# Mixture-of-experts routing: a slot-to-token table and gathered rows instead of scattered rows

### What is the reference?

```python
x = x + _L1_ffn_ref(_layernorm(x, axis=-1), Wg, bg, W1, b1, W2, b2)

def _L1_ffn_ref(x, Wg, bg, W1, b1, W2, b2):        # d = 256, f = 1024, E = 8, TOP_K = 2
    gate_scores = jax.nn.softmax(x @ Wg + bg, axis=-1)
    topk_scores, topk_idx = jax.lax.top_k(gate_scores, TOP_K)
    topk_scores = topk_scores / (jnp.sum(topk_scores, axis=-1, keepdims=True) + 1e-08)
    onehot = jax.nn.one_hot(topk_idx, NUM_EXPERTS, dtype=x.dtype)
    combine_w = jnp.einsum('bsk,bske->bse', topk_scores, onehot)
    output = jnp.zeros_like(x)
    for e in range(NUM_EXPERTS):
        h = jax.nn.gelu(x @ W1[e] + b1[e])
        y = h @ W2[e] + b2[e]
        output = output + y * combine_w[..., e:e + 1]
    return output
```

### Which lines change?

`route` no longer moves the normalised rows to slots. SyncE stores them to HBM in the order of the tokens. The gate has its (padded) columns stationary and the tokens moving, then four transposes. Prefix sums over the tiles are made in four doubling steps. A table from slot to token is made on TensorE: for each of 32 groups of 128 choices, a one-hot of the slot's place in its tile times a one-hot of its tile, marked with the group's code and with the token's place. `experts` gathers the rows of a tile by that table with an indirect DMA, adds the second bias on VectorE, and holds the last sum, so that `combine` is gone. The constants and W2 are requested from `project_out` and `normalise` on. The zeroing of the slots (three DMAs during the first attention) is gone.

```diff
 def route(k, r, xn, scratch):
     # sync
-            sp.dma_start(wg_sb[:, :, :], wg.rearrange("(k p) n -> p k n", p=P)).then_inc(loaded, 16)
...
-            for e in range(E):
-                sp.dma_start(r.w2[:, e, :, :], w2[e].rearrange("(k p) n -> p k n", p=P)).then_inc(weights_in, 16)
+            for g in range(NG):
+                sp.dma_start(scratch.x[g * G:(g + 1) * G, :].rearrange("(t p) n -> p t n", p=P),
+                             xn[:, g * TPG:(g + 1) * TPG, :]).then_inc(xn_stored, 16)
+            sp.wait_ge(xn_stored, NG * 16)
     # gpsimd
-            for n in range(2 * NT):
-                choice, t = divmod(n, NT)
-                pool.indirect_dma_start(out=scratch.x[:, :], out_offset=bass.IndirectOffsetOnAxis(ap=r.slot[:, choice, t:t + 1], axis=0),
-                                        in_=xn[:, t, :], in_offset=None).then_inc(scattered, 16)
-            pool.wait_ge(scattered, 2 * NT * 16)
+            pool.wait_ge(hot_tiles, 1)
+            pool.tensor_tensor(marks[:, :, 0, :], hot_tile[:, :, :],
+                               codes[:, :].unsqueeze(2).to_broadcast([P, N, SLOT_TILES]), ALU.mult).then_inc(marks_done, 1)
     # tensor
-            for t in range(NT):
-                for kd in range(KD):
-                    last = pe.matmul(k.ps[:, 0, t * E:(t + 1) * E], k.xt[:, kd, t * P:(t + 1) * P], wg_sb[:, kd, :],
-                                     start=kd == 0, stop=kd == KD - 1)
+            for kd in range(KD):
+                for g in range(NG):
+                    last = pe.matmul(k.ps[GATES * g:GATES * (g + 1), 0, :], r.wg[:, kd, :], k.xt[:, kd, g * G:(g + 1) * G],
+                                     start=kd == 0, stop=kd == KD - 1, skip_group_check=True)
             last.then_inc(gated, 1)
+            pe.wait_ge(logits_copied, 1)
+            for j in range(TPG):
+                last = pe.transpose(k.ps[:, 1, j * P:(j + 1) * P], gates[:, j * P:(j + 1) * P], k.ident[:, :])
...
+            pe.wait_ge(marks_done, 1)
+            pe.wait_ge(lanes_done, 1)
+            for n in range(N):
+                pe.wait_ge(hot_lanes, n + 1)
+                last = pe.matmul(k.ps[:, 2, 0:2 * SLOT_TILES], hot_lane[:, n, :], marks[:, n, :, :].rearrange("p v s -> p (v s)"),
+                                 start=n == 0, stop=n == N - 1)
     # scalar
+            act.wait_ge(hot_tiles, 1)
+            act.activation(marks[:, :, 1, :], hot_tile[:, :, :], ACT.Copy, scale=r.idle[:, 0:1]).then_inc(lanes_done, 1)
     # vector
-            for t in range(NT):
-                step(dve.tensor_tensor(upto[:, t + 1, :], upto[:, t, :], total[:, t, :], ALU.add))
+            for s in range(4):
+                far = 1 << s
+                ins = dve.tensor_tensor(counts[:, s + 1, HEAD:, :], counts[:, s, HEAD:, :],
+                                        counts[:, s, HEAD - far:HEAD + NT - far, :], ALU.add)
...
+            dve.tensor_tensor(hot_tile[:, :, :], starts[:, 0:SLOT_TILES].unsqueeze(1).to_broadcast([P, N, SLOT_TILES]),
+                              start[:, :].unsqueeze(2).to_broadcast([P, N, SLOT_TILES]), ALU.is_equal).then_inc(hot_tiles, 1)
+            for n in range(N):
+                dve.tensor_scalar(hot_lane[:, n, :], iota_b[:, :], lane[:, n:n + 1], None, ALU.is_equal).then_inc(hot_lanes, 1)
...
+            dve.wait_ge(inverted, 1)
+            step(dve.tensor_copy(second[:, :], k.ps[:, 2, SLOT_TILES:2 * SLOT_TILES]))
+            step(dve.scalar_tensor_tensor(out=source[:, :], in0=k.ps[:, 2, 0:SLOT_TILES], scalar=float(P),
+                                          in1=second[:, :], op0=ALU.mult, op1=ALU.add))
+            step(dve.tensor_scalar(second[:, :], source[:, :], float(CODE * P + T), float(T), ALU.is_ge, ALU.mult))
+            step(dve.tensor_tensor(token[:, :], source[:, :], second[:, :], ALU.subtract))
+            own.did(dve.tensor_scalar(r.token[:, :], token[:, :], -float(CODE * P), 0.0, ALU.add, ALU.max))
+            own.did(dve.tensor_tensor(r.row[:, :], source[:, :], r.idle[:, :], ALU.max))
...
-            for t in range(NT):
-                dve.wait_ge(b2_ready, t + 1)
-                dve.tensor_tensor(k.x[:, t, :], k.x[:, t, :], k.ps[:, 5 + t % 2, 0:D], ALU.add).then_inc(b2_added, 1)

-def experts(k, r, scratch):
+def experts(k, r, scratch, spare, out):
     # gpsimd
+            def gather(n):
+                if n < SLOT_TILES:
+                    wait(pool, x_turned, n - 1)
+                    pool.indirect_dma_start(out=xs[:, n % 2, :], out_offset=None, in_=scratch.x[:, :],
+                                            in_offset=bass.IndirectOffsetOnAxis(ap=r.token[:, n:n + 1], axis=0)
+                                            ).then_inc(x_in[n % 2], 16)
+            for n in range(4):
+                gather(n)
+            for n in range(SLOT_TILES):
+                gather(n + 4)
                 pool.wait_ge(y_copied, n + 1)
-                pool.indirect_dma_start(out=scratch.y[:, :], out_offset=bass.IndirectOffsetOnAxis(ap=to[:, s:s + 1], axis=0),
-                                        in_=ys[:, s, :], in_offset=None).then_inc(y_out[s], 16)
-            bodies(pool, step)
+                pool.indirect_dma_start(out=scratch.y[:, :], out_offset=bass.IndirectOffsetOnAxis(ap=r.row[:, n:n + 1], axis=0),
+                                        in_=ys[:, n % 2, :], in_offset=None).then_inc(y_out[n % 2], 16)
     # vector
-                dve.tensor_copy(ys[:, s, :], k.ps[:, 6, s * D:(s + 1) * D]).then_inc(y_copied, 1)
+                dve.tensor_tensor(ys[:, s, :], k.ps[:, 6, s * D:(s + 1) * D], b2[:, s, :], ALU.add).then_inc(y_copied, 1)
+                if exists(i, s + 2):
+                    wait(dve, y_copied, n + 1)
+                    take_bias(s, e)
     # sync
+            for u in range(2):
+                sp.wait_ge(y_out[u], (NB + (u == 0)) * 16)
+            for n in range(2 * NG):
+                g, choice = divmod(n, 2)
+                wait(sp, added, (n - TPG + 1) * TPG)
+                first = SLOT_TILES * P + choice * T + g * G
+                sp.dma_start(rows[:, n % TPG, :, :], scratch.y[first:first + G, :].rearrange("(t p) n -> p t n", p=P)
+                             ).then_inc(y_in[n % TPG], 16)

 def program(nc, d, out):
+            project_out(k, w_o["x1o"], d["L1_xattn_bo"], attn, [r.small_in, r.w2_in[0]])
-            normalise(k, [], keep=attn)
-            route(k, r, attn, scratch, d["L1_ffn_Wg"], d["L1_ffn_bg"], d["L1_ffn_b1"], d["L1_ffn_W2"], d["L1_ffn_b2"])
-            experts(k, r, scratch)
-            combine(k, r, scratch, out)
+            normalise(k, [], keep=attn, ahead=[r.w2_in[1]])
+            route(k, r, attn, scratch)
+            experts(k, r, scratch, attn, out)
```

More of the change, by code:

```diff
@@ L39 @@
 SLOT_TILES = 2 * NT + E - 1
-SLOT = D + 2
-IOTA = 40
+IOTA = P
 LN_EPS = 1e-5
@@ L152, in load_tokens, with normalise @@
     k.stats_known = True
-def normalise(k, loads, keep=None, arriving=()):
+def normalise(k, loads, keep=None, arriving=(), ahead=()):
     nc = k.nc
@@ L180, in _ @@
                 sp.dma_start(dst, src).then_inc(loaded, 16)
+            for a in ahead:
+                a.start(sp)
             wait(sp, loaded, 16 * len(loads))
@@ L234, in _, with project_out @@
                 last.then_inc(turned, 1)
-def project_out(k, w, bias, attn):
+def project_out(k, w, bias, attn, ahead=()):
     nc = k.nc
@@ L252, in _ @@
                 sp.dma_start(bb[:, :], bias.partition_broadcast(P)).then_inc(bias_in, 16)
+            for arriving in ahead:
+                arriving.start(sp)
         @block.gpsimd
@@ L1844, in _, with route @@
                 weight(t)
-def route(k, r, xn, scratch, wg, bg, b1, w2, b2):
+def route(k, r, xn, scratch):
     nc = k.nc
     k.next_block()
[L1858 to L1864, removed]
-    with ExitStack() as c, nc.Block() as block:
[L1866 to L1872, removed]
+    own_sem, gated, logits_copied, logits_turned = k.sem("own"), k.sem("gated"), k.sem("logits_copied"), k.sem("logits_turned")
+    exp_ready, exp_done, constants, counts_zeroed = k.sem("exp_ready"), k.sem("exp_done"), k.sem("constants"), k.sem("counts_zeroed")
+    both_done, scanned, counted = k.sem("both_done"), k.sem("scanned"), k.sem("counted")
+    lanes_known, hot_tiles, marks_done, lanes_done = k.sem("lanes_known"), k.sem("hot_tiles"), k.sem("marks_done"), k.sem("lanes_done")
+    hot_lanes = k.sem("hot_lanes")
+    inverted, xn_stored = k.sem("inverted"), k.sem("xn_stored")
+    N = 2 * NT
+    HEAD = NT // 2
+    CODE = SLOT_TILES
+    GATES = 32
+    with ExitStack() as c, nc.Block() as block:
+        gates = k.xt[:, 0, 0:G]
         logit = k.sb(c, "logit", [P, NT, E])
@@ L1881, in route @@
         hot = k.sb(c, "hot", [P, 2, NT, E])
[L1882 to L1886, removed]
+        counts = k.sb(c, "tile_counts", [P, 5, HEAD + NT, E], BF16)
+        ones_b = k.sb(c, "ones_b", [P, P], BF16)
+        before_b = k.sb(c, "before_b", [P, P], BF16)
```

(202 more changed lines are left out.)

107 lines of the change are left out of this document (37 added, 70 removed).

### What did one profiled run look like?

How to read it: one execution, slowest core, us unless ns; L and a number is a source line. 1 busy time by engine, 2 the same in 40 slices (tenths; PEclk the granted TensorE clock), 3 DMA queues, 4 the chain that set the end, 5 groups by cost and what they waited for, 6 DMA issues and landing times. The chain is left out here.

```text
span 1498.3 us, 26083 instructions
## 1 busy us (share of the span) xinstructions
PE 1249.5 (83%) x8848; PEld 750.2 (50%) x8851; DVE 806.8 (54%) x1809; ACT 763.5 (51%) x1457; POOL 318.3 (21%) x554
## 2 busy tenths in 40 slices
PE   4869999999999878985666998898854499999991
PEld 2313444444444364443254634644552499999991
DVE  5877777777777154327876445733444123332233
ACT  3827777777777723653874675246310133333330
POOL 2822222222222201136400000211205211111110
PEclk8959999999999999997688999999965699999996
DMA  6670443321320011000001000420063111111115
GB/s 206 223 230 24 112 106 94 87 65 34 76 66 23 2 38 57 2 4 18 1 1 34 1 1 4 150 114 2 4 193 109 55 39 35 39 35 35 37 34 175
DMA packets 66880, 96.09 MB, mean 64 GB/s; under 512 B 11089, under 2 KB 56947, under 8 KB 65235
## 3 DMA queue, kind: packets, MB, share of 16 engines
q1 hardware_dynamic: 61254, 83.29, 19.3%
q0 software_dynamic: 3408, 9.34, 1.7%
q10 hardware_dynamic: 2112, 2.10, 0.4%
HBM read 65.15 MB, written 29.17 MB: 63 GB/s over the span
## 5 line engine op out<-in xcount | busy, mean ns | idle before, releaser
L824 DVE CUSTOM_DVE_ANT_0 faded_scores_sb<-banks,inner_sb 128x1024 f32<-128x1024 f32 x256 | 303.3, 1222 | 92.2 <-PE banks L663 90.9
L923 ACT ACTIVATE xt_sb<-banks 128x512 f32<-128x512 f32 x344 | 178.9, 604 | 71.8 <-PE banks L670 71.8
L670 PE MATMUL banks<-q_stack_sb,k_stack_sb 99*128 99x128 bf16 (+3 forms) x960 | 180.4, 296 | 5.9 <-ACT xt_sb L923 2.6
L663 PE MATMUL banks<-k_stack_sb,q_stack_sb 96*128 96x512 bf16 (+3 forms) x704 | 163.1, 337 | 7.2 <-DVE peak_sb L824 4.1
L670 PEld LDWEIGHTS banks<-q_stack_sb,k_stack_sb 99*128 99x128 bf16 x960 | 70.4, 97 | 159.5 <-ACT xt_sb L923 66.6
L2105 PEld LDWEIGHTS banks<-slots_xt_sb,tile_w_sb 128*128 128x128 f32 x1248 | 147.0, 194 | 1.9
L2105 PE MATMUL banks<-slots_xt_sb,tile_w_sb 128*128 128x128 f32 x1248 | 147.1, 277 | 0.0
L2117 PE MATMUL banks<-experts_w_sb,xt_sb 128*128 x624 | 141.2, 379 | 1.3 <-issue 1.3
L2151 ACT ACTIVATE slots_xt_sb<-banks 128x256 f32<-128x256 f32 x39 | 14.9, 383 | 214.5 <-PE banks L2091 214.5
L2117 PEld LDWEIGHTS banks<-experts_w_sb,xt_sb 128*128 128x128 f32 x624 | 115.5, 190 | 15.8 <-issue 1.7
L923 ACT ACTIVATE probs_sb<-banks 128x512 f32<-128x512 f32 x168 | 87.4, 605 | 34.0 <-PE banks L670 34.0
(11 more groups left out here) (308 smaller groups left out, 2086.6 us busy)
## 6 DMA issues: line engine op xcount, KB each, us to landing
experts_w_sb<-in_L_ffn_W SPq DMA_DIRECT2D x16, 1024.0 KB, 12.0
k_stack_sb<-k_parts SPq DMA_DIRECT2D x48, 256.0 KB, 4.8
q_stack_sb<-q_parts SPq DMA_DIRECT2D x96, 128.0 KB, 3.5
q_parts<-parts_sb SPq DMA_DIRECT2D x16, 384.0 KB, 2.6
k_parts<-parts_sb SPq DMA_DIRECT2D x16, 384.0 KB, 3.5
slots_x<-zeros_sb SPq DMA_DIRECT2D x3, 1677.0 KB, 10.9
slots_x_sb<-slots_x SPq DMA_DIRECT2D x39, 129.0 KB, 2.1
xt_sb<-outputs_y SPq DMA_DIRECT2D x8, 512.0 KB, 6.3
```

The lines of the kernel that those rows point to most:

```text
L663: last = pe.matmul(k.ps[:, 2 * (tile % 2) + half, lo - half * G:hi - half * G], stacks.q[0:ROWS, g % 3, version, h, j * P:(j + 1) * P], st ...
L670: return pe.matmul(k.ps[:, bank, at:at + hi - lo], stacks.k[0:ROWS + PARTS, g // 2 % 2, version, h, kt * P:(kt + 1) * P], stacks.q[0:ROWS ...
L824: dve.tensor_tensor_reduce(out=junk[:, tile % 2, :], in0=tile_scores(tile), in1=inner[:, window(tile)], scale=1.0, scalar=-3.0e38, op0=ALU ...
L923: act.activation(out, k.ps[:, bank_of((exp_done, u + 1)), :], ACT.Exp).then_inc(exp_done, 1)
```

### How fast was the old version?

| what | value |
|---|---|
| time, median of 3 runs | 1498.95 us (1497.92 to 1499.29) |
| the profiled execution's own time | 1500.03 us |
| its span in the trace | 1498.3 us |
| PE / DVE / ACT / POOL busy over the span | 83% / 54% / 51% / 21% |
| first matmul of the gate | 1102.54 us |
| first matmul of the experts | 1183.29 us |
| last scatter of an expert tile issued | 1469.98 us |
| PE busy from 1140 to 1150, 1150 to 1160, 1160 to 1170, 1170 to 1180 us | 9.65, 2.43, 0.00, 0.00 us |

### What was predicted before the run?

Routing was taken as one serial chain, the experts behind it as TensorE-bound. First expert matmul 45 us earlier, gate's 13 us included, and last sum about 1 us earlier: 1452 us predicted, range 1443 to 1461.

### What happened to the run time?

The edit saved 3.3% of the run time.

The kernel after takes 1448.59 us (median of 4 runs, 1446.9 to 1450.6); the kernel before, on the same chip, 1498.64 us (4 runs, 1497.92 to 1499.29). The ratio is 0.9667, with a 95% interval of 0.965 to 0.9683: 50 us less. The predicted 1452 us was 3.4 us too high, inside its range of 1443 to 1461.

The account below looks back on a forecast made before the run.

Parts of the forecast that it names:

- The gate: Routing's start: earlier constants and eight matmuls with 32 stationary columns replace 64; logits near 1103.5, minus 13 us.
- From the one-hots (which expert each token chose) to the first expert matmul: Routing after the choice: 27.5 us instead of 60 us, so the first expert matmul starts near 1138 instead of 1183.
- prefix sums, slots, tile one-hots: Routing after the one-hots: small VectorE steps, about 7.5 us.
- table: Slot-to-token table in the routing: GpSimd's product 3.6 us, then 32 matmuls 6.4 us, together 10 us.
- decoding and weights: Routing step behind the table: 2.5 us.
- end of the block: Change from the routing block to the experts' new block: 2.5 us.
- gather, transposes, copy: Start of the experts' block, ahead of the first expert matmul: 5 us.
- GpSimd's product: In the table: 1248 elements, priced from 738 ns for 256, 3.6 us.
- the 32 matmuls: In the table, after GpSimd's product: about 0.2 us each, 6.4 us.
- The experts keep their pace: Experts' block, bound by TensorE: 39 tiles stay at about 286 us, so routing savings are saved whole.
- The feared outcome: Experts' tiles: GpSimd's gathers and scatters hold TensorE back 1.3 us or more per tile, giving 1504 us; slower 0.03.
- The end: After the experts' tiles: the last sum starts about 1 us earlier, without a new block.

### Why was the prediction right, and which of its steps were off?

**The main cause.** Between the choice of the experts and their first matmul, the old kernel put 32 indirect DMAs of 128 rows through GpSimd's queue, and nothing else ran at the end: TensorE and VectorE stood idle from 1160 to 1170 us. The new kernel builds the table in 7.5 us and lets the experts' tiles gather their own rows, under TensorE's work. With those 32 scatters put back into the new kernel, into an array that nobody reads, the time rose from 1448.59 to 1485.29 us, 36.7 us, with the scatters 1.27 us apart. That is the price of the queue. The load of the second expert layer's weights (W2, 8 MB) has no part in it: in the old kernel nothing moved any more from 1130 to 1132 us, and the first scatter was issued at 1133.80. Beside the scatters of the old kernel the 16 DMA engines were busy for only 0.29 of the time (104 GB/s from 1140 to 1173 us, against 348 under the load of W2). In the two traces the stretch from the slots to the first expert matmul fell from 50.74 to 20.27 us, as the table and the first gather take back a part. The Trainium skill, "DMA: Bandwidth & Descriptors", section "Latency and other measured facts", gives a DMA issued from GpSimd about 1 us to its first byte, for the emission by GpSimd. The trace agrees as far as the emission goes: GpSimd is busy for 0.96 us per scatter, with 0.30 us between two; the first byte itself stands in no row.

**The gate: minus 13 us ahead of the logits forecast; 14.4 us measured, of other parts than thought.** The new gate keeps its columns stationary and lets the tokens move, and its constants are loaded earlier. The prediction let it start at once, with the constants in, and allowed 2 us for the matmuls; they took 2.8. (It took the eight of the program for eight of the trace, but the trace counts each float32 matmul of either gate twice: sixteen now, and the 64 of before are 32 in the program.) The gate itself, first matmul to logits, fell from 13.86 to 4.73 us, 9.1 us. With the old gate put back the kernel took 1457.25 us, 8.7 us more. The wait for constants, 4.2 us from the block's first load (1098.39) to the first matmul, was gone as forecast, but half of it came back in another place, which the prediction had not seen: the normalisation's last copy ended at 1094.89 and the gate began only at 1097.26, because SyncE was issuing the loads of W2 in that block until 1096.82, and a block ends with its last engine. Net 2.0 us, so that the gate and its start brought 11.1 us, 1.9 fewer than forecast. The remaining 3.3 us came from far upstream and were not forecast; they go with the granted clock of the first projections (0.68 and 1.00 from 24 to 40 us in the two profiles). Whether removing the zeroing of the slots contributes to them stays open: with it put back the kernel took 1449.06 us, within the spread. The clock fell without the zeroing too: in the new kernel with the old gate put back, which has none, it was 0.89 in the same stretch. That the parts came to nearly 13 us is luck.

**From the one-hots (which expert each token chose) to the first expert matmul: 27.5 us forecast, 24.6 measured, 60.2 before.** This is the term that carried the sum. Its parts, by the profile of after:

| part | forecast, us | measured, us |
|---|---|---|
| prefix sums, slots, tile one-hots (1108.55 to 1115.24) | 7.5 | 6.7 |
| table (to the last matmul, 1122.77) | 10 | 7.5 |
| decoding and weights (to 1125.79) | 2.5 | 3.0 |
| end of the block (to the first gather, 1128.11) | 2.5 | 2.3 |
| gather, transposes, copy (to 1133.18) | 5 | 5.1 |

The step that failed is the size of the table. GpSimd's product was priced at 3.6 us by a float32 sum of two tiles (738 ns for 256 elements); over 1248 bfloat16 elements it took 2.31 us, and the 32 matmuls, priced at 6.4 us, took 5.0. And the table was not bound by the 32 matmuls, as the prediction had it: VectorE's 32 one-hots of the slots' places, which the matmuls wait for one by one, were not in the forecast; they take 7.31 us and end at 1122.47, 0.3 us before the last matmul.

**The experts keep their pace.** 285.52 us for 39 tiles before, 285.09 after. The feared outcome, GpSimd's queue holding TensorE back by 1.3 us per tile, did not come: TensorE was busy for all of the 266 us from 1134 on, and GpSimd for 70.

**The end: about 1 us forecast, 2.2 measured.** The last sum no longer has a block of its own. From the last tile's copy to the first load of the last sum it was 5.62 us and is 3.12 us now.

**The sum.** Forecast 47 us; 50.0 us by the medians, 52.7 between the two profiles. The largest misses towards a faster kernel are the clock upstream (3.3 us, in no term of the sum), the stretch with the table (2.9 us) and the end (1.2 us); the gate missed the other way (1.9 us). So the main term was right in its mechanism, while the closeness of the total is in part luck: the misses partly cancel.

### What carries over to other kernels?

When every row must be moved before a block may go on, count the DMAs of that queue, not the bytes: 32 indirect scatters cost 37 us of waiting, while 39 indirect gathers under a busy TensorE cost nothing that the trace shows (285.09 us for the tiles, 285.52 before). That the count and not the bytes set the pace is argued from the DMA engines' busy share of 0.29 beside the scatters; no run here changed the bytes of a scatter. Build the inverse table once and let each consumer fetch what it needs. And when a serial block gets shorter, look at what ran under it. With W2's load put back into the routing block, it was the last to end there, and VectorE stood idle for 7.95 us before its first copy for the experts; put earlier, its issue holds the normalisation's block for about 2 us. The times of the two kernels, 1449.73 and 1448.59 us, do not tell them apart.

### What was not expected of the hardware?

- GpSimd issued an indirect DMA of 128 rows every 1.27 us on average, in the kernel before (31 steps from 1133.80 to 1173.25 us) as in the new one with the scatters put back (39.49 us for 31 steps). In neither did a load of weights run beside them.
- A small matmul with a fresh weight load per 8 columns costs 0.2 us, at a granted clock of 0.57: 64 of them 12.7 us. Sixteen with 32 stationary columns and 512 moving took 2.8 us, at 0.69 from 1097 to 1100 us.
- GpSimd's product of bfloat16 elements ran at 2311 / 1248 = 1.85 ns per element; its float32 sum in the same program at 731 / 256 = 2.86 ns. The two differ in length, type and operation, and no run here tells these apart.
- SyncE took 12.3 us to issue six 1 MB loads, until 1096.82, with 348 GB/s moved from 1088 to 1097 us; the block's last copy had ended at 1094.89, and the next block's first matmul came at 1097.26.
